# Bind attention with one scaled operand, sigmoid on ScalarE, LayerNorm sums on TensorE and transposes ahead of the value scaling

### Which function is being tuned?

```python
def _L1_attn_ref(x, bv_q, bv_k, bv_v):        # x is the LayerNorm of h
    xh = x.reshape(B, T, 4, 256)
    Q = xh * _ste_sign(bv_q)                  # one vector of 256 per head
    K = xh * _ste_sign(bv_k)
    V = xh * _ste_sign(bv_v)
    scores = jnp.einsum('bthd,bshd->bhts', Q, K) * 256 ** (-0.5)
    causal = jnp.tril(jnp.ones((T, T), dtype=bool))
    attn = jnp.where(causal, jax.nn.sigmoid(scores * 4.0), 0.0)
    return jnp.einsum('bhts,bshd->bthd', attn, V).reshape(B, T, D)
...
h = h + _L1_attn_ref(_layernorm(h, axis=-1), L1_attn_bv_q, L1_attn_bv_k, L1_attn_bv_v)
h = h + _L1_ffn_ref(_layernorm(h, axis=-1), ...)
```

### Which lines change?

The scores are made from one scaled operand: k times q (a vector made once) times the normalised x, against the unscaled x. The product for the next chunk is made at the end of a pass, that of the first chunk in a block of its own ahead of the loop. The sigmoid is one ScalarE activation. Transposes take the unscaled x, and the scaling by v is part of the addition to h. Both LayerNorm sums are eight accumulating TensorE products each, with a matrix of 1/1024, straight from h and from the squares. The transposes alternate between banks 5, 6 and 1, 2, the products between five banks, and two buffers of normalised x take turns.

```diff
@@ -1261,106 +1261,124 @@
             t.close()
 
         o = W_AT
-        q3, k3, v3 = (words(o + i * CW, KT, CT) for i in range(3))
-        v3_tok = [words(o + 3 * CW + i * D, D, rows=S) for i in range(CB)]
-        att = words(o + 3 * CW + CB * D, CB, HDH, S, rows=S)
-        ln_open(LN_BY_VECTOR)
-        V.layer(["Q", "K", "one", "rec", "keep"] + [f"res{m}" for m in range(KT)])
-        G.layer(["V"])
-        AC.layer(["ex"] + [f"vt{b}" for b in range(CB)])
-        PE.layer(["S"] + [f"Vt{b}" for b in range(CB)] + [f"O{m}" for m in range(KT)])
-        LAYER = 2
+        kx = words(o, KT, CT)
+        v3_tok = [words(o + CW + i * D, D, rows=S) for i in range(CB)]
+        att = words(o + CW + CB * D, CB, HDH, S, rows=S)
+        qk = words(o + CW + CB * D + CB * HDH * S, KT)
+        xnb = [xn, xc]
+        VT_BANK, O_BANK = (5, 1, 5, 1), (5, 6, 7, 3, 4)
+        KX = Steps(sem("bound_key_steps"))
+        V.layer(["qk"], 1)
+        KX.layer(["kx"], NC + 1)
+        ln_open(LN_BY_TENSOR)
+
+        def bound_keys_v(v, c, x):
+            KX.here = 0
+            v.tensor_tensor(kx, x, qk.unsqueeze(2).broadcast_to([P, KT, CT]), ALU.mult).then_inc(KX.done("kx"), 1)
+
         with nc.Block() as block:
             @block.vector
             def _(v):
-                with v.Fori(0, NC) as c:
-                    V.here = 0
-                    n = c
-                    c1 = following(v, c)
-                    wide = lambda x: bind[x].unsqueeze(2).broadcast_to([P, KT, CT])
-                    v.wait_ge(PE.sem, PE.prev("S", c))
-                    v.tensor_tensor(q3, xn, wide("q"), ALU.mult).then_inc(V.done("Q"), 1)
-                    v.tensor_tensor(k3, xn, wide("k"), ALU.mult).then_inc(V.done("K"), 1)
-                    ln_v1(v, n, h_chunk(c1))
-                    ln_v2(v, n, h_chunk(c1))
-                    v.wait_ge(AC.sem, AC.at("ex", c))
-                    v.tensor_scalar(att, att, 1.0, None, ALU.add).then_inc(V.done("one"), 1)
-                    own(v, V, c)
-                    v.reciprocal(att, att).then_inc(V.done("rec"), 1)
-                    own(v, V, c)
-                    v.tensor_tensor(att, att, const("causal_t", S).unsqueeze(1).unsqueeze(1)
-                                    .broadcast_to([S, CB, HDH, S]), ALU.mult).then_inc(V.done("keep"), 1)
-                    ln_v3(v, n, sq2)
-                    ln_v4(v, n)
-                    ln_v5(v, n, [(G.sem, G.at("V", c))])
-                    for m in range(KT):
-                        v.wait_ge(PE.sem, PE.at(f"O{m}", c))
-                        v.tensor_tensor(h_tile(c, m), PS[:, 5 + m % 3, 0:CT], h_tile(c, m), ALU.add
-                                        ).then_inc(V.done(f"res{m}"), 1)
-
-            @block.gpsimd
-            def _(g):
-                with g.Fori(0, NC) as c:
-                    G.here = 0
-                    g.wait_ge(LV.sem, LV.prev("out", c))
-                    g.wait_ge(PE.sem, PE.prev("Vt3", c))
-                    g.tensor_tensor(v3, xn, bind["v"].unsqueeze(2).broadcast_to([P, KT, CT]), ALU.mult
-                                    ).then_inc(G.done("V"), 1)
+                v.tensor_tensor(qk, bind["q"], bind["k"], ALU.mult).then_inc(V.done("qk"), 1)
+                v.wait_ge(V.sem, V.at("qk"))
+                bound_keys_v(v, 0, xn)
+
+        V.close()
+        V.layer(["keep"] + [f"res{m}" for m in range(KT)])
+        AC.layer(["sig"] + [f"vt{b}" for b in range(CB)])
+        PE.layer(["S"] + [f"Vt{b}" for b in range(CB)] + [f"O{m}" for m in range(KT)])
+        with nc.Block() as block:
+            @block.vector
+            def _(v):
+                with v.Fori(0, NC, 2) as even:
+                    for slot in range(2):
+                        c = even + slot
+                        V.here = 0
+                        n = c
+                        c1 = following(v, c)
+                        ahead = xnb[1 - slot]
+                        ln_v2(v, n, h_chunk(c1), dst=ahead)
+                        v.wait_ge(AC.sem, AC.at("sig", c))
+                        v.tensor_tensor(att, att, const("causal_t", S).unsqueeze(1).unsqueeze(1)
+                                        .broadcast_to([S, CB, HDH, S]), ALU.mult).then_inc(V.done("keep"), 1)
+                        for m in range(KT):
+                            if m == 3:
+                                ln_v4(v, n)
+                                ln_v5(v, n, x=ahead, dst=ahead)
+                                v.wait_ge(LV.sem, LV.at("out", n))
+                                bound_keys_v(v, c + 1, ahead)
+                            v.wait_ge(PE.sem, PE.at(f"O{m}", c))
+                            v.scalar_tensor_tensor(out=h_tile(c, m), in0=PS[:, O_BANK[m % 5], 0:CT],
+                                                   scalar=bind["v"][:, m:m + 1], in1=h_tile(c, m),
+                                                   op0=ALU.mult, op1=ALU.add).then_inc(V.done(f"res{m}"), 1)
 
             @block.scalar
             def _(a):
-                a.preload_act_table_set("natural_log_exp_and_others")
-                with a.Fori(0, NC) as c:
-                    AC.here = 0
-                    n = c
-                    a.wait_ge(PE.sem, PE.at("S", c))
-                    a.wait_ge(PE.sem, PE.prev("O7", c))
-
-                    a.activation(att.rearrange("p b h s -> p b (h s)"), PS[0:S, 1:5, 0:HDH * S], ACT.Exp, scale=-0.25
-                                 ).then_inc(AC.done("ex"), 1)
-                    ln_a1(a, n, sq2)
-                    for b in range(CB):
-                        a.wait_ge(PE.sem, PE.at(f"Vt{b}", c))
-                        a.activation(v3_tok[b].rearrange("p (n w) -> p n w", n=2), PS[0:S, 5:7, :], ACT.Copy
-                                     ).then_inc(AC.done(f"vt{b}"), 1)
-                    ln_a2(a, n)
+                with a.Fori(0, NC, 2) as even:
+                    for slot in range(2):
+                        c = even + slot
+                        AC.here = 0
+                        n = c
+                        a.wait_ge(PE.sem, PE.at("S", c))
+                        a.wait_ge(PE.sem, PE.prev("O7", c))
+                        a.activation(att.rearrange("p b h s -> p b (h s)"), PS[0:S, 1:5, 0:HDH * S], ACT.Sigmoid,
+                                     scale=0.25).then_inc(AC.done("sig"), 1)
+                        for b in range(CB):
+                            if b == 1:
+                                ln_a1(a, n, sq2, xnb[1 - slot])
+                            a.wait_ge(PE.sem, PE.at(f"Vt{b}", c))
+                            a.activation(v3_tok[b].rearrange("p (n w) -> p n w", n=2),
+                                         PS[0:S, VT_BANK[b]:VT_BANK[b] + 2, :], ACT.Copy
+                                         ).then_inc(AC.done(f"vt{b}"), 1)
+                        ln_a2(a, n)
 
             @block.tensor
             def _(pe):
-                with pe.Fori(0, NC) as c:
-                    PE.here = 0
-                    n = c
-                    pe.wait_ge(V.sem, V.at("K", c))
-                    for b in range(CB):
-                        for hd in range(HDH):
-                            for f in range(2):
-                                k = 2 * hd + f
-                                mm = pe.matmul(PS[0:S, 1 + b, hd * S:(hd + 1) * S], k3[:, k, b * S:(b + 1) * S],
-                                               q3[:, k, b * S:(b + 1) * S], start=f == 0, stop=f == 1)
-                    mm.then_inc(PE.done("S"), 1)
-                    ln_p1(pe, n)
-                    pe.wait_ge(G.sem, G.at("V", c))
-                    for b in range(CB):
-                        if b:
-                            pe.wait_ge(AC.sem, AC.at(f"vt{b - 1}", c))
-                        else:
-                            pe.wait_ge(V.sem, V.prev("res7", c))
-                        for k in range(KT):
-                            mm = pe.transpose(PS[0:S, 5 + k // 4, k % 4 * P:k % 4 * P + P], v3[:, k, b * S:(b + 1) * S],
-                                              ident)
-                        mm.then_inc(PE.done(f"Vt{b}"), 1)
-                    ln_p2(pe, n)
-                    pe.wait_ge(V.sem, V.at("keep", c))
-                    pe.wait_ge(AC.sem, AC.at("vt3", c))
-                    for m in range(KT):
-                        if m >= 3:
-                            pe.wait_ge(V.sem, V.at(f"res{m - 3}", c))
+                with pe.Fori(0, NC, 2) as even:
+                    for slot in range(2):
+                        c = even + slot
+                        PE.here = 0
+                        n = c
+                        c1 = following(pe, c)
+                        x = xnb[slot]
+                        LP.here = 0
+                        pe.wait_ge(LV.sem, LV.prev("n1", n))
+                        ln_sum_p(pe, "mean", h_chunk(c1), mean_ps)
+                        pe.wait_ge(KX.sem, KX.at("kx", c))
+                        pe.wait_ge(V.sem, V.prev("res4", c))
```

(37 more changed lines are left out.)

### Where does the old version spend its time?

How to read it: one execution, slowest core, us unless ns; L and a number is a source line. 1 busy time by engine, 2 the same in 40 slices (tenths; PEclk the granted TensorE clock), 3 DMA queues, 4 the chain that set the end, 5 groups by cost and what they waited for, 6 DMA issues and landing times. The chain is left out here.

```text
span 5272.8 us, 86374 instructions
## 1 busy us (share of the span) xinstructions
PE 4048.3 (77%) x34114; PEld 3194.6 (61%) x34114; DVE 3496.2 (66%) x3473; ACT 1407.8 (27%) x2605; POOL 1276.5 (24%) x678
## 2 busy tenths in 40 slices
PE   0378888889879966666676766677978888886888
PEld 0267766677667756655444444444767777775777
DVE  8764545644546667756899999996666655664444
ACT  1432222222231112211544444442022222222000
POOL 2322223322320000000555555551002212120000
PEclk9778777888778976567899999998996667766999
DMA  0410000000020000000100000001010000001000
GB/s 24 169 40 26 26 18 9 26 26 26 23 108 1 0 0 0 0 9 8 62 33 33 33 33 33 33 0 70 0 48 2 2 1 1 1 1 69 25 16 24
DMA packets 18173, 139.57 MB, mean 26 GB/s; under 512 B 3772, under 2 KB 4424, under 8 KB 6504
## 3 DMA queue, kind: packets, MB, share of 16 engines
q1 hardware_dynamic: 17896, 135.48, 6.6%
HBM read 109.65 MB, written 24.76 MB: 25 GB/s over the span
## 5 line engine op out<-in xcount | busy, mean ns | idle before, releaser
L325 PE MATMUL banks<-arena 128*128 128x260 bf16 x4864 | 1361.5, 280 | 169.4 <-DVE arena L379 102.0
L326 PE MATMUL banks<-arena 128*128 128x260 bf16 x4864 | 1352.2, 278 | 0.0
L327 PE MATMUL banks<-arena 128*128 128x260 bf16 x4864 | 1351.3, 278 | 0.0
L1541 POOL TENSOR_TENSOR arena<-arena 128x1040 f32<-128x1040 f32 x256 | 629.1, 2458 | 742.5 <-DVE arena L1574 396.7
L1639 PE MATMUL banks<-arena 128*128 128x260 f32 x2048 | 561.4, 422 | 229.8 <-DVE arena L1574 228.9
L325 PEld LDWEIGHTS banks<-arena 128*128 128x128 bf16 x4864 | 477.0, 98 | 290.3 <-issue 155.5
L1639 PEld LDWEIGHTS banks<-arena 128*128 128x128 f32 x2048 | 400.9, 205 | 388.5 <-DVE arena L1574 324.8
L1562 DVE TENSOR_TENSOR_SCAN arena<-banks,arena 128x1040 f32<-128x1040 f32 x256 | 591.8, 2312 | 8.5 <-issue 5.3
L326 PEld LDWEIGHTS banks<-arena 128*128 128x128 bf16 x4864 | 483.8, 99 | 110.7 <-issue 0.6
L327 PEld LDWEIGHTS banks<-arena 128*128 128x128 bf16 x4864 | 476.2, 98 | 84.2
L1602 ACT ACTIVATE banks<-arena 128x256 f32<-128x256 f32 x1024 | 426.1, 463 | 377.6 <-DVE arena L1562 377.5
(11 more groups left out here) (233 smaller groups left out, 5457.3 us busy)
## 6 DMA issues: line engine op xcount, KB each, us to landing
arena<-bc_scratch SPq DMA_DIRECT2D x8, 4160.0 KB, 13.7
arena<-h_scratch SPq DMA_DIRECT2D x16, 1040.0 KB, 5.0
arena<-in_qkv_w SPq DMA_DIRECT2D x12, 1024.0 KB, 4.9
h_scratch<-arena SPq DMA_DIRECT2D x1, 8320.0 KB, 22.3
out_h<-arena SPq DMA_DIRECT2D x8, 1040.0 KB, 3.9
arena<-in_base_w SPq DMA_DIRECT2D x8, 1024.0 KB, 8.0
h_scratch<-arena SPq DMA_DIRECT2D x7, 1040.0 KB, 4.6
arena<-h_scratch SPq DMA_DIRECT2D x1, 7280.0 KB, 21.0
```

Of the source, the lines that this page charges most:

```text
L325: pe.matmul(out, w_of(k, 0), x_of(k, 0), start=first and k == 0, stop=False)
L326: pe.matmul(out, w_of(k, 0), x_of(k, 1), start=False, stop=False)
L327: mm = pe.matmul(out, w_of(k, 1), x_of(k, 0), start=False, stop=last and k == kts - 1)
L1541: g.tensor_tensor(st[i % ST], ux[:, m, :].unsqueeze(1).broadcast_to([P, UN, CT]), words(BC_AT + slot * BC_W + q * UW, UN, CT), ALU.mult).t ...
```

### How fast was the old version?

| | before |
|---|---|
| device time, median of 3 | 5264.68 us |
| the profiled execution's own time, and its span | 5274.56 us, 5272.8 us |
| start of Q, first and last of the 8 passes | 1922.9 and 2214.8 us |
| VectorE busy in 2006.3 to 2048.0 us (41.7 us) | 29.61 us |
| TensorE busy in the same stretch, mean granted clock | 28.50 us, 0.58 |
| VectorE, mean of one: sum over features (two a pass) | 3.83 and 3.81 us |
| VectorE: reciprocal; Q; K; causal mask | 6.65; 2.33; 2.75; 1.24 us |
| ScalarE: exponential of the scores; square; one copy of transposed values (four a pass) | 1.03; 1.94; 1.02 us |
| ScalarE: the one table load ahead of the stage | 1.28 us |

### What happened to the run time?

New time over old: 0.9873, so faster.

The changed kernel takes 5200.40 us (median of 4 runs, 5190.13 to 5203.78) against 5266.21 us before (4 runs, 5260.61 to 5268.53): a ratio of 0.9873, 95% interval 0.9856 to 0.9890, or 66 us less. The profiled execution of the changed kernel took 5190.13 us, with a span of 5188.1 us.

A forecast was written before the change was run, and what follows sets the result against it. TensorE was taken to bound the bind attention, its clock deciding: 27 us a pass, near 14.5 less than today, 115 over eight passes, against about 5 for the new block, giving 5155 us, range 5125 to 5212 us.

The forecast's parts named there:

- The ring of waits: Bind attention: VectorE and TensorE, each busy some 29 us of a 41.7 us pass, hand over to one another; TensorE becomes the bound.
- About 17 us of VectorE's work off the ring: Bind attention pass: both sums over features, the reciprocal with its add, and one of Q and K leave VectorE's turns.
- Full speed of TensorE nearly throughout: Bind attention: TensorE's clock stays full nearly throughout, so a pass takes 27 us, with products at 7 us, half of 14.12.
- The case with the products wholly at half speed: Bind attention: should the products with the values still fall to half speed, a pass takes about 34 us, the kernel 5205 us.
- A dense LayerNorm sum ahead of scores and products brings the clock up: Bind attention: short waits and a dense TensorE sum, 4 us each, before scores and products give full speed nearly throughout.
- Only the bind attention changes: Whole kernel: only the eight bind attention passes change, saving 115 us in all; no other stage has a term.
- A block ahead of the loop, counted at 5 us: Ahead of the bind attention loop: the new block costs about 5 us.

### Why was the prediction right, and where it missed?

**Main cause.** The kernel became 66 us faster because a pass of the bind attention fell from 41.7 to about 29.4 us, by two steps of about the same size. First, TensorE no longer waits ahead of the scores for VectorE to make Q and K. That wait was 5.2 us in a typical pass and 44.9 us over the eight, and it is gone, since the one scaled operand is made at the end of the pass before, beside the products. No run puts this part alone back; but with the LayerNorm sums and the sigmoid both put back on VectorE, and this part kept, the stage takes 288.9 us against 332.5 before, and a pass 36.3 us. Second, the time between the scores and the products is no longer set by VectorE's chain of sum, reciprocal and mask: with those two parts put back the kernel takes 5229.8 us, against 5180.9 for the changed kernel with ten idle products, which move its last loop to its old place. The transposes over two pairs of banks are needed as well: put back on one pair, a pass takes 34.3 us and the kernel 5217.6. In all the stage gained 91.8 us in the profiled executions; some 20 us were lost again to the fetching of instructions, 13.8 us of them seen in the last stage of the profiled execution.

**The time as a whole.** The forecast added up to 5155 us in a range of 5125 to 5212, and 5200.4 us were measured, near the slow end. That it lies inside owes something to luck: the passes gained less than forecast, and a loss was added that had no term.

**The ring of waits: right.** The prediction said that no engine fills a pass, that VectorE's turns leave the ring, and that TensorE becomes the bound. TensorE is busy for 26.2 of 29.5 us of a pass after the change, its wait for Q and K is gone, and its only stops are two of 1.6 us for ScalarE.

**About 17 us of VectorE's work off the ring: more than was needed.** The sums put back alone left the kernel at 5175.7 us, the sigmoid put back alone at 5182.3 us, both level with 5180.9 us. Taking out either part alone makes VectorE's stretch short enough; taking out the other as well adds nothing.

**Full speed of TensorE nearly throughout: this step failed.** The clock is full for scores, transposes, second sum and the first of the products, then falls to half in their middle. The products of the attention with the values, counted at 7 us a pass, took 9.2 and 10.3, and the LayerNorm sum that follows them, counted at 4, took 5.1 to 6.3. These two terms make the pass 29.4 us and not 27. Scores (4 counted, 3.95 measured), the second LayerNorm sum (4 and 3.7), and transposes with their waits (8 and 7.2) were sized well. The case with the products wholly at half speed, priced at 34 us a pass and 5205 us, ended near the measured time by accident: the pass was nowhere near 34 us.

**A dense LayerNorm sum ahead of scores and products brings the clock up: in part right, and worth nothing net.** With the sums on VectorE the clock was 0.50 over all of the products, which took 13.75 us; yet a pass took 30.0 us, as TensorE was spared some 9 us of sums. That run also put a wait of 1.85 us ahead of the products, so whether the sums or the missing wait raise the clock is not shown.

**Only the bind attention changes: this step failed.** The forecast left out that 472 more TensorE instructions ahead of a later loop move that loop. In the changed kernel the last stage fetched 34 packets of instructions where 7 were enough before, and stopped three times for up to 7.1 us. Ten idle products ahead of that loop brought back 7 packets and 5180.9 us; 54 of them in the kernel before made it slower, from 5270.6 to 5284.7 us. In the forecast, 115 us were expected from the passes and 98 were measured (eight times 12.3), and some 20 us of loss (5200.4 less 5180.9) had no term. The profiled execution, the fastest of its four, shows 13.8 us of such a loss in the last stage.

**A block ahead of the loop, counted at 5 us: about right.** The stage of 240.7 us is 5.4 us longer than eight passes of 29.4, while before it was 1.1 us shorter than eight of 41.7. So its start costs some 6 us more; the runs do not part the block from the first pass's own waits.

### What carries over to other kernels?

Work that one engine needs at the start of a pass can be made at the end of the pass before, beside the work of another engine; here that took out a wait of 5.2 us a pass. Where two chains run side by side between two uses of an engine, the longer one sets the time, and a part that makes the other still shorter shows nothing when it is undone alone; find all chains of about that length before pricing a part, and undo parts in pairs to see what they do. A stop of TensorE is paid twice when it lets the clock fall, and an operation moved onto TensorE to keep its clock up has to earn back its own time. When a change adds instructions ahead of a long loop, look at the packets of the instruction queue and at waits on issue in the later stages, even those whose code is the same.

### What did the runs show of the hardware?

- A TensorE loop that needs 7 packets of 16 KB (0.11 MB) was fetched once for its four rounds in the kernel before. With 216 idle instructions put ahead of it, it was fetched in every round, 34 packets in all, with three stops of up to 4.9 us; in the changed kernel they were up to 7.1 us. The Trainium skill ("Runtime: NRT & Kernel Launch", Instruction fetch mechanics) says that instruction memory is refilled in blocks of 256 instructions, and that a taken branch to a block which is not in the current window waits for a fetch; the packets and the stops at each return of the loop agree. It gives this memory as only two lines of 16 KiB, and for TensorE as 128 KiB; seven packets fetched once for four rounds fit in the 128 KiB and differ from the two lines, and the measurement decides. Why the limit falls just between these two places of the loop was not tried beyond the two shifts.
- The granted clock fell from 1.00 to 0.50 in the middle of products of 65x65 by 65x128 during which TensorE was busy without a gap. It stayed at 0.50 for all of their 13.75 us where TensorE came to them from waits of 1.65 and 1.85 us, and it rose again in the sums of 128x260 (0.50 in the first 2.12 us, 0.85 in the next 2.74). The runs don't isolate which property of the products does it.
- Copying transposed values through one pair of banks let the clock fall between the transposes: 1.00 in the first 3.61 us, 0.58 in the next 7.58. The Trainium skill ("TensorE: Matmul & The Clock Gate", HAM oscillation) describes the like for bursts of products with waits for DMA between them, each burst starting at the low clock again. Here the waits were for ScalarE, 2.51, 1.65 and 1.11 us; the transposes behind them at 1.97 us against 1.04, and the sum at 5.62 against 3.67, agree.
- Without a preloaded table set, ScalarE loaded three tables a pass at 1283 ns each: for the sigmoid, for Ln and for Exp. With a table set that has Ln and Exp loaded once ahead of the loop, and the sigmoid made from an exponential on ScalarE and a reciprocal on VectorE, all three were gone; the kernel stayed where it was (5182.3 us against 5180.9), as the products then waited 0.52 us for the mask.
